# Position stage: unnormalised softmax weights turned one step behind their scores, sums from extra head columns, masked keys by transfers, residual on GpSimd

**Trace summary.** The page is one execution under the profiler, slowest core; times in us unless marked ns, Lnnn a source line. Parts: engine busy times, 40 slices in busy tenths (PEclk is TensorE's granted clock), DMA queues, the critical chain, the costliest instruction groups (busy, mean ns, idle before and its releaser), DMA issues. The chain is left out here.

```text
span 1140.3 us, 25100 instructions
## 1 busy us (share of the span) xinstructions
PE 1077.0 (94%) x8056; PEld 993.9 (87%) x8056; DVE 911.6 (80%) x2299; ACT 808.0 (71%) x1834; POOL 548.9 (48%) x504
## 2 busy tenths in 40 slices
PE   7899999999999889999998998799999999999995
PEld 7699999999999778778887877699989999999995
DVE  5577877877876589999999988997767877777872
ACT  2367777777776579888888888667667777777751
POOL 0022212212212223477887766588865644555756
PEclk8899999999999899999999999899999999999998
DMA  8333534533521213344545476678787868776764
GB/s 305 127 98 98 161 115 116 165 114 115 155 79 66 74 44 103 105 148 147 163 154 148 149 219 209 156 193 221 164 212 184 197 184 204 195 197 173 185 131 54
DMA packets 119770, 171.81 MB, mean 151 GB/s; under 512 B 15036, under 2 KB 90716, under 8 KB 119644
## 3 DMA queue, kind: packets, MB, share of 16 engines
q1 hardware_dynamic: 93052, 136.00, 37.6%
q0 software_dynamic: 26592, 34.24, 16.5%
HBM read 104.04 MB, written 67.97 MB: 151 GB/s over the span
## 5 line engine op out<-in xcount | busy, mean ns | idle before, releaser
L1499 POOL DMA_INDIRECT out_rows<-y,row x142 | 238.5, 1680 | 154.0 <-DVE y L2153 61.9
L183 PE MATMUL gh<-w2h,hh 128*128 128x256 f32 x568 | 160.7, 283 | 2.6 <-issue 2.6
L185 PE MATMUL gh<-w2h,hl 128*128 128x256 f32 x568 | 160.8, 283 | 0.0
L184 PE MATMUL gh<-w2l,hh 128*128 128x256 f32 x568 | 160.7, 283 | 0.0
L1693 ACT ACTIVATE xh<-gs,ln 128x512 fp32r<-128x512 f32 (+1 forms) x78 | 53.4, 736 | 112.5 <-PE gs L191 112.5
L1469 POOL DMA_INDIRECT slot_rows<-kept,slot x104 | 107.0, 1029 | 28.8 <-issue 28.2
L183 PEld LDWEIGHTS gh<-w2h,hh 128*128 128x128 f32 x568 | 108.9, 192 | 3.9 <-issue 2.8
L184 PEld LDWEIGHTS gh<-w2l,hh 128*128 128x128 f32 x568 | 108.9, 192 | 1.2
L185 PEld LDWEIGHTS gh<-w2h,hl 128*128 128x128 f32 x568 | 108.9, 192 | 0.0
L974 POOL TENSOR_TENSOR layer_low<-whole,layer_high 128x528 fp32r<-128x528 f32 x32 | 41.7, 1324 | 121.1 <-ACT layer_high L892 121.1
L978 POOL TENSOR_SCALAR spread<-mv 128x2 f32<-128x2 f32 x32 | 7.0, 217 | 187.1 <-DVE mv L1143 185.8
(11 more groups left out here) (391 smaller groups left out, 3878.4 us busy)
## 6 DMA issues: line engine op xcount, KB each, us to landing
w1e<-in_moe_w SPq DMA_DIRECT2D x39, 512.0 KB, 5.8
w2e<-in_moe_w SPq DMA_DIRECT2D x39, 512.0 KB, 3.9
xr<-slot_rows SPq DMA_DIRECT2D x32, 532.0 KB, 5.7
xg<-x_rows SPq DMA_DIRECT2D x62, 260.0 KB
x_rows<-x SPq DMA_DIRECT2D x32, 264.0 KB, 2.8
xT<-in_xT SPq DMA_DIRECT2D x32, 256.0 KB, 2.7
x<-in_x SPq DMA_DIRECT2D x32, 256.0 KB, 3.1
out_rows<-res SPq DMA_DIRECT2D x64, 128.0 KB, 2.5
```

The lines of the kernel that those rows point to most:

```text
L183: nc.tensor.matmul(out, at_a(ah), at_b(bh), start=first, stop=False, skip_group_check=True)
L184: nc.tensor.matmul(out, at_a(ah), at_b(bl), start=False, stop=False, skip_group_check=True)
L185: return nc.tensor.matmul(out, at_a(al), at_b(bh), start=False, stop=last, skip_group_check=True)
L1499: g.indirect_dma_start(out=out, out_offset=bass.IndirectOffsetOnAxis(ap=row[m % NR][:, t:t + 1], axis=0), in_=y[m % 2][:, t, :], in_offset ...
```

**Old kernel.**

- time, median of 3 runs: 1145.7 us
- the profiled execution's own time: 1142.12 us
- its span: 1140.3 us
- PE busy: 1077.0 us (94%)
- DVE busy: 911.6 us (80%)
- ACT busy: 808.0 us (71%)
- POOL busy: 548.9 us (48%)
- mean granted TensorE clock: 0.98 of full speed

**Reference program.**

```python
ln1 = layer_norm(hidden_states)
q, k, v = split(ln1 @ qkv_weight.T)               # 16 query heads, 4 key/value heads, 16 columns each
scores = einsum('bgqsd,bgtd->bgqst', qb, kb) * scale   # b: position, s/t: the 32 rows
scores = where(causal, scores, lowest)
attn = softmax(scores, axis=-1)
ao = einsum('bgqst,bgtd->bgqsd', attn, vb)
h1 = hidden_states + ao @ proj_weight.T
x = layer_norm(h1)
logits = x @ router_weight                        # top 2 of 8 experts, each with a capacity
return h1 + moe_out
```

**Patch.** The weights go unnormalised from the exponential to TensorE, which turns them in the next step. The value tile gets four more columns, marks of the key head, so that the product with the turned weights also yields each head's sum; the product is now laid out with rows on the partitions. VectorE takes the reciprocal of the sums and scales the product, and 16 matmuls with the identity turn it back for the projection. From the third pair on, the masked key and value tiles are filled by eight transfers per pair within SBUF instead of by VectorE. The residual matmul and its copy are replaced by one GpSimd addition, the normalisation of the rows comes a step later, and in the first stage the sum of the two halves that were stored is left out.

```diff
...
@@ -1148,13 +1148,6 @@
                         after(dve, act_did["nrm"], k - 2, u)
                         v.scalar_tensor_tensor(shift[:, u, :], mv[:, u, :, 0], -1.0, rstd[:, u, :],
                                                ALU.mult, ALU.mult).then_inc(dve_did["shift"], 1)
-                        after(dve, act_did["x2"], k - 1, u)
-                        if u == 0:
-                            after(dve, pool_did["layer"], k - 1, 0)
-                        else:
-                            after(dve, pe_did["pT"], min(k, I1 - 1), 1)
-                        v.tensor_tensor(total12[u], x12[u][:, :, 0:D], x12[u][:, :, D:2 * D], ALU.add
-                                        ).then_inc(dve_did["sum"], 1)
 
             pipeline(step, -2, 0)
             splits(Wc, pr.Wc)
...
+            def key_heads(j):
+                after(sp, pe_did["score"], j - 2, U2 - 1)
+                after(sp, pe_did["vT"], j - 2, U2 - 1)
+                for g in range(NKV):
+                    rows = slice(g * HD, (g + 1) * HD)
+                    sp.dma_start(kvd[j % 2][rows, :, g * TG * S:(g + 1) * TG * S],
+                                 pr.pairs[rows, j, U2 * DC * P:].rearrange("p (u n) -> p u n", u=U2)
+                                 ).then_inc(kv_in[j % 2], 16)
+                    rows = slice(KV1 + g * HD, KV1 + (g + 1) * HD)
+                    sp.dma_start(kvd[j % 2][rows].rearrange("p u n -> p (u n)").rearrange("p (m n) -> p m n", n=P)
+                                 [:, :, g * S:(g + 1) * S], pr.kv[rows, j]).then_inc(kv_in[j % 2], 16)
+
+            def step(k):
+                if k + 2 <= LAST:
+                    key_heads(k + 2)
+                if k >= 2:
+                    after(sp, dve_did["h1"], k - 2, U2 - 1)
+                    if k - 1 <= LAST:
+                        load(k - 1, x2, slice(D, D + WIDE), x2_in)
+                    after(sp, pool_did["res"], k - 2, U2 - 1)
+                    if k - 1 <= LAST:
+                        load(k - 1, x1, slice(0, D), x1_in)
+                    store(k - 2)
+
+            load(0, x2, slice(D, D + WIDE), x2_in)
+            load(0, x1, slice(0, D), x1_in)
+            for k in range(EARLY_STORES + 2):
+                step(k)
...
+                    if k > 2:
+                        pool.wait_ge(stored, 16 * (k - 2))
+                    after(pool, dve_did["h1"], k - 2, U2 - 1)
+                    pool.wait_ge(x1_in, 16 * (k - 1))
+                    g.tensor_tensor(res[:], h1[:, :, 0:D], x1[:], ALU.add).then_inc(pool_did["res"], 2)
...
-                if has(k):
-                    for u in places:
-                        after(pool, dve_did["rden"], k, u)
-                        g.tensor_tensor(pw[k % 2][u][:], pw[k % 2][u][:], den[:, u, :].unsqueeze(2)
-                                        .broadcast_to([P, TG * NKV, S]), ALU.mult).then_inc(pool_did["soft"], 1)
...
+                    keys = kvd[k % 2]
                     for u in places:
                         after(pe, dve_did["sub"], k - 1, u)
                         t_.matmul(ps_s[u][:], pr.queryb[:].rearrange("p j s -> p (j s)"),
                                   pr.causalb[0:KV1].rearrange("p t g s -> p (t g s)"),
                                   start=True, stop=False, skip_group_check=True)
-                        after(pe, act_did["q"], k, u)
-                        after(pe, dve_did["kv"], k, u)
-                        after(pe, act_did["v"], k - 1, u)
+                        if u == 0:
+                            after(pe, act_did["q"], k, U2 - 1)
+                            after(pe, act_did["v"], k - 1, U2 - 1)
+                            if k >= 2:
+                                pe.wait_ge(kv_in[k % 2], 16 * 2 * NKV * (k // 2))
+                        if k < 2:
+                            after(pe, dve_did["kv"], k, u)
+                            after(pe, pool_did["kv"], k, u)
                         for t in range(TG):
-                            score = t_.matmul(ps_s[u][:, t * P:(t + 1) * P], qg[u][:, t].rearrange("p j s -> p (j s)"),
-                                              kvd[u][0:KV1, t].rearrange("p g s -> p (g s)"),
+                            score = t_.matmul(ps_s[u][:, t * P:(t + 1) * P],
+                                              qg[:, u, t],
+                                              keys[0:KV1, u].rearrange("p (g t s) -> p g t s", g=NKV, t=TG)[:, :, t],
                                               start=False, stop=True, skip_group_check=True)
-                            turned_v = t_.transpose(ps_v[u][:, t * KV1:(t + 1) * KV1],
-                                                    kvd[u][KV1:P, t].rearrange("p g s -> p (g s)"),
+                            turned_v = t_.transpose(ps_v[0][:, (u * TG + t) * KV1:(u * TG + t + 1) * KV1],
+                                                    keys[KV1:P, u, t * P:(t + 1) * P],
                                                     pr.cst[KV1:P, C_ID + KV1:C_ID + P])
                         score.then_inc(pe_did["score"], 1)
                         turned_v.then_inc(pe_did["vT"], 1)
                 if has(k - 2):
-                    for u in places:
-                        after(pe, act_did["ao"], k - 2, u)
-                        after(pe, act_did["res"], k - 3, u)
-                        for h in range(2):
-                            ins = t_.matmul(ps_h[u][:, 0:WIDE], aoT[u][:, h].rearrange("p t s -> p (t s)"),
-                                            pr.wproj[:, h, :], start=(h == 0), stop=(h == 1), skip_group_check=True)
-                        ins.then_inc(pe_did["h"], 1)
+                    after(pe, act_did["ao"], k - 3, U2 - 1)
+                    for u in places:
+                        after(pe, dve_did["norm"], k - 2, u)
+                        for t in range(TG):
+                            for jp in range(2):
+                                rows = slice(jp * KV1, (jp + 1) * KV1)
+                                ins = t_.matmul(ps_v[1][rows].rearrange("p (u h t s) -> p u t h s", u=U2, h=2, t=TG)[:, u, t],
+                                                ao[rows, u, t * KV1:(t + 1) * KV1],
+                                                pr.cst[rows, C_ID + jp * KV1:C_ID + (jp + 1) * KV1]
+                                                .rearrange("p (h s) -> p h s", h=2), start=True, stop=True)
+                        ins.then_inc(pe_did["turn"], 1)
                 if has(k - 1):
                     for u in places:
-                        after(pe, pool_did["soft"], k - 1, u)
-                        after(pe, act_did["ao"], k - 2, u)
+                        after(pe, act_did["exp"], k - 1, u)
+                        after(pe, dve_did["norm"], k - 2, u)
                         for t in range(TG):
                             ins = t_.transpose(ps_w[u][:, t * P:(t + 1) * P],
                                        pw[(k - 1) % 2][u][:, t * NKV:(t + 1) * NKV, :].rearrange("p g s -> p (g s)"),
                                        pr.ident)
                         ins.then_inc(pe_did["wT"], 1)
+                if has(k - 2):
+                    after(pe, act_did["ao"], k - 2, U2 - 1)
+                    for m in chosen_at(k - 2):
+                        pe.wait_ge(rank_out, m + 1)
+                    for u in places:
+                        after(pe, dve_did["h1"], k - 3, u)
+                        for h in range(2):
+                            ins = t_.matmul(ps_h[u][:, 0:WIDE],
+                                            aoT[:, u, h * TG * S:(h + 1) * TG * S],
+                                            pr.wproj[:, h, :], start=(h == 0), stop=(h == 1), skip_group_check=True)
+                        ins.then_inc(pe_did["h"], 1)
                 if k == I2 + 2:
                     layer1(0, range(0, 1))
                 if k == 1:
-                    pe.wait_ge(values_blank, 2 * U2)
+                    pe.wait_ge(heads_marked, 2 * U2)
                 if has(k - 1):
+                    after(pe, act_did["v"], k - 1, U2 - 1)
                     for u in places:
                         after(pe, act_did["wT"], k - 1, u)
-                        after(pe, act_did["v"], k - 1, u)
                         for t in range(TG):
-                            ins = t_.matmul(ps_w[u][:, t * P:(t + 1) * P], vb[(k - 1) % 2][u][:, t, :],
-                                            pwT[u][:, t].rearrange("p j s -> p (j s)"), start=True, stop=True)
+                            ins = t_.matmul(ps_w[u][:, t * VN:(t + 1) * VN], pwT[u][:, t].rearrange("p j s -> p (j s)"),
+                                            vb[(k - 1) % 2][:, u, t, :], start=True, stop=True)
                         ins.then_inc(pe_did["av"], 1)
                 for m in chosen_at(k - 1):
-                    if m != LAST_BATCH:
-                        after(pe, act_did["v"], min(k, I2 - 1), 0)
...
+            def heads(k):
 
                 if k > 0:
```

(182 more changed lines are left out.)

97 lines of the change are left out of this document (41 added, 56 removed).

**After the run.** The kernel needs nearly the same time, 0.33% more.

The kernel takes 1147.96 us (median of 20 runs, 1145.61 to 1156.86), the kernel before 1144.69 us beside it (20 runs). The ratio is 1.0033, 95% interval 1.0018 to 1.0048: slower by 2 to 5.5 us. The time lies inside the forecast range of 1106 to 1156 us, but on the other side of the kernel before: faster was forecast.

What follows compares the result with a forecast made beforehand. VectorE was to fall near 6.9 us a step, leaving TensorE the bound: terms summing to 8.1 to 8.5 us, counted 8.15. Gaining 0.55 us over 32 steps, 17 us less 3, gave 1131 us, between 1106 and 1156.

Steps and rivals of the forecast that it cites:

- the 3 us: Start and drain of the position stage: grow longer by 3 us, taken off the 17 us gained in the steps.
- GpSimd loses work: Position stage: ScalarE and GpSimd lose work as VectorE does; no size given.
- 8.69 us for a step: Position stage before the change: one step, from first score matmul to the next, 567.48 to 576.17 us.
- the forecast's 8.15: Step after the change: counted as 8.15 us from a sum of 8.1 to 8.5, a gain of 0.55 us.
- TensorE's work would be the step: Position stage after the change: VectorE falls to near 6.9 us a step, so TensorE sets the step.
- Turning the product back: TensorE, new: 16 matmuls of 64 columns, 32 passes, some 1.5 to 2 us a step.
- the product stayed at 1.82 us: TensorE's product, 68 columns for 128: may fall from 1.9 to 1.4 us if weight loads allow it.
- The forecast's other side: TensorE: small matmuls cost 3.8 us a step, product stays 1.9; kernel about 1178 us; chance of slower 0.20.
- Two of its sums: TensorE's step after the change: 8.1 to 8.5 us as forecast, 9.5 to 10 us on the other side.

**Why the prediction was wrong: the drain was left at 3 us, and GpSimd's addition was taken for free.**

**The main cause.** The forecast was 17 us gained in the steps and 3 lost in a longer start and drain. The steps gained 6.2 us and the drain of the stage lost 12.5: from the last scores to the first expert matmul the kernel before took 22.7 us and the kernel after 35.2. The kernel is slower because that loss is twice the gain. The largest part of it that an experiment gives back is a late load. Just ahead of the last pairs the transfer queue waits for slot stores; the change put eight key transfers, 5.4 us of issuing, between that wait and the load of x, and VectorE waited 4.95 us for it. With the wait placed behind that step's transfers the kernel took 0.9994 of the time before (0.9968 to 1.0020) instead of 1.0033, and the drain 31.9 us. So the late load is 3.4 of the 12.5 us of the drain and some 4.5 us of the time, known to about 3 us either way. The step that failed is the 3 us: the forecast had no reason for that size and had looked at the queue nowhere.

**GpSimd's addition.** The forecast said that GpSimd loses work, and it did (32.15 to 29.13 us of 40). But its residual addition now lies where VectorE's routing operations run, and two of them that read both inputs from SBUF did not end until it had: the scan took 1.34 us for 0.28 and the comparison with the best logit 1.20 for 0.21, once each per batch of routing. With the addition on VectorE instead (0.68 us a step more there) both fell to 0.29 and 0.21 us, two steps with routing took 17.4 us for 18.3, and the kernel took 0.9995 of the time before (0.9968 to 1.0023). The Trainium skill, page SBUF — State Buffer, section Who interferes with whom, says that a VectorE instruction with two SBUF inputs contends with a GpSimd instruction that reads SBUF, that the port pair they share is an exclusive lock, and that issue order decides who blocks. The trace agrees: the scan began 0.09 us behind the addition and ended 0.16 us behind its end.

**Both together.** With the wait moved, the addition on VectorE and TensorE kept busy in the drain by matmuls whose result is not used, the kernel took 0.9949 of the time before (0.9927 to 0.9971). Keeping TensorE busy alone gave 1.0037 (1.0009 to 1.0065), so the two other edits carry it: without these two costs the change would have gained about half a per cent, still under half of the forecast.

**The size of the step.** The forecast took 8.69 us for a step of the kernel before and gained 0.55 us on 32 of them, 17 us. Over 29 steps the mean fell from 8.74 to 8.53 us, by 0.21. 8.69 was a step with routing; plain ones took 8.33. TensorE had already been close to the limit there, so that what VectorE shed, 7.5 us of every 40, was worth only the difference on TensorE: 7.93 for 8.33 us. 7.93 is even less than the forecast's 8.15; had all 29 steps taken it, the gain would have been 23.6 us. The forecast went wrong by taking one length for every step: it has no term for routing, and two of every four steps took 10.0 and 8.3 us with it. GpSimd's addition is 0.95 us of such a pair; the rest of it was not taken apart.

**The terms of TensorE.** That TensorE's work would be the step was right for plain steps, which have no gap. Of the terms two were off, in opposite directions. Turning the product back took 1.08 us, not 1.5 to 2; the product stayed at 1.82 us, not 1.4, though it had 68 columns for 128. The Trainium skill, page TensorE: Matmul & The Clock Gate, section LDWEIGHTS (loading the stationary operand), gives the time of a weight load as its number of columns divided by 1.2, in ns; for 128 columns that is an estimate of 107 ns. The trace's 16 passes in 1.82 us, 114 ns each, lie just above it; that the loads set this pace was not tried. The forecast's other side (turns at 0.118 us a pass, a step of 9.5 to 10 us) did not happen: a turn took 34 ns a pass, and the kernel was slower for another reason than the one given. Two of its sums do not come out of its own terms: they give 8.1 to 8.6 us where it has 8.1 to 8.5, and 10.9 for the other side.

**What stays open.** With both causes gone and TensorE kept busy the drain is still 27.6 us, 5 above the kernel before. In the trace the last pair now goes from product through scaling, turn, copy and projection, two hops more than before, where the copy came right behind the product: from the start of its product to that of its projection it takes 5.7 us, an added matmul group among it, for 3.4. That would be 2.3 of the 5 us; no run tried it. Two edits shortened the drain without a gain in time that shows: the low parts of the first expert's weights made earlier (33.0 us, ratio 1.0038) and TensorE kept busy through the drain, at full clock (32.1 us, ratio 1.0037). In their traces the stretch behind is 2.5 and 1.5 us longer. In the first, TensorE's busy time grew by 2.2 us there, with a lower clock for a while; in the second, its waits for VectorE and ScalarE grew, and another 2.7 us went at the start of the stage, at the lower clock, where the edit changes nothing. Whether the expert stage takes back such gains, or these executions happened to lose them, single profiles can't tell, and intervals of 0.3% to either side leave room for gains of some 3 us.

**What to carry to other kernels.**

Judge a change to a pipelined stage also by its drain: read what the last items wait for, and look at the order of the transfer queue wherever a wait stands in it, since each transfer put behind that wait and ahead of a load delays the load by its issue time (5.4 us for eight here). Work moved to GpSimd is not free for VectorE if a VectorE operation with two inputs in SBUF starts beside it; look at which VectorE operations will run beside it. Take a step's length from several steps, with and without the side work, before counting a gain on all of them.

**What the runs showed of the hardware.**

32 passes with 64 rows, 64 columns of weights and 64 moving columns, alternating between the two diagonal quarters of the array, took 1.08 us, 34 ns each, where 16 passes on the full array took 1.82 us, 114 ns each. In the kernel before, GpSimd's scaling of the softmax weights had held up VectorE as well, so that the price of such a meeting could be read before the change. The groups before and after, 420 to 660 us:

```profile
L2020 DVE SCALAR_TENSOR_TENSOR shift<-mv,rstd 128x2 f32<-128x2 f32 x28 | 19.1, 682 | 1.1 <-POOL rstd L1451 0.4 <-issue 0.2
```

```profile
L1991 DVE SCALAR_TENSOR_TENSOR shift<-mv,rstd 128x2 f32<-128x2 f32 x28 | 4.4, 156 | 7.9 <-issue 7.4 <-POOL rstd L1464 0.4
```

The same operation on two columns took 0.68 us beside that scaling and 0.16 us without it.
